# Side work of the second dense attention placed behind the tiles without weighted sums

## What was changed

The projections, the values, the turns of the input and of the output of the second attention change their places in the common order. They stood at the ends of groups of three tiles (behind tiles 8, 13, 16, 19 and 21 of a pair), and now stand behind tiles 9, 11, 12, 14 and 15, by a new generator `between`. The four output steps of a batch came as turn 0, projection 0, turn 1, projection 1, and now as turn 0, turn 1, projection 0, projection 1. The four projections of a batch lay in three places of one pair and one of the next, and are now two in each. "divide" keeps its place behind tile 10. The first attention keeps its order. `cost` is set and not used.

```diff
@@ norms @@
-                    if b and k in (1, 4):
-                        yield "xa", 2 * b + k // 4
-                    if b and k in (2, 5):
-                        yield "xt", 2 * b + k // 4
+                    if b and k in (1, 3):
+                        yield "xa", 2 * b + k // 3
@@ order @@
                                     if p and at < 9 and at % 2 == 0:
                                         yield "pv", p - 1, 3 + at // 2
+                                    yield from between(p, at)
                                 if k == 2 and p:
                                     yield "evac", p - 1
-                            if k == 3 and p:
+                            if first and k == 3 and p:
                                 yield "divide", p - 1
                             if mix and p and k % 2 == 0 and 4 * (p - 1) + k // 2 < NC + 4:
                                 yield "row", 4 * (p - 1) + k // 2
-                            yield from spread(p, k)
-                            if not first:
+                            if first:
+                                yield from spread(p, k)
+                            else:
                                 yield from norms(p, k)
@@ new @@
+                def between(p, at):
+
+                    b, i, cost = p // 8, p % 8, 0
+                    if at == 10 and p:
+                        yield "divide", p - 1
+                    if i == 0 and b and at in (11, 12, 14, 15):
+                        yield ("turn", "proj")[at > 13], b - 1, at - 14 if at > 13 else at - 11
+                        cost = 2
+                    if b + 1 < NB and i in (1, 2) and at in (9, 12):
+                        yield "qk", b + 1, i - 1, at // 12, 0
+                        yield "split", b + 1, i - 1, at // 12
+                        cost = 4
+                    if b + 1 < NB and i == 5 and at in (9, 12):
+                        yield "v", b + 1, at // 12
+                        cost = 4
+                    b = {0: 1, 7: 2, 15: 3}.get(p)
+                    if b and at in (9, 15):
+                        yield "xt", 2 * b + at // 15
+                        cost = 2
```

## The computation

```python
x = (sequence - mean) / jnp.sqrt(var + EPS) * ln_gamma + ln_beta
q = _split_heads(x @ Wq.T + bq)
k = _split_heads(x @ Wk.T + bk)
v = _split_heads(x @ Wv.T + bv)
scores = jnp.einsum('bhqd,bhkd->bhqk', q, k) / HEAD_DIM ** 0.5
scores = jax.nn.sigmoid(scores - mu) * jnp.exp(scores)
scores = scores / jnp.sum(scores, axis=-1, keepdims=True)
out = jnp.einsum('bhqk,bhkd->bhqd', scores, v)
out = out.transpose(0, 2, 1, 3).reshape(b, s, h * hd)
return out @ Wo.T + bo
```

## Where the time went without the edit

| what | value |
|---|---|
| time, median of 3 runs (lowest, highest) | 3975.39 us (3975.29, 3980.74) |
| profiled execution, span | 3981.0 us |
| TensorE matmul busy | 3298.0 us (83%) |
| VectorE busy | 2648.5 us (67%) |
| ScalarE busy | 2568.8 us (65%) |
| GpSimd busy | 1415.7 us (36%) |
| ScalarE in the tiles of the second attention (L671) | 931.6 us busy; 79.8 us idle before them, 73.7 us of it until TensorE's scores (L506) |
| VectorE products of the second attention (L822) | 577.6 us busy; 112.9 us idle before them |

### One profiled run, no edit

One profiled execution on the slowest core, in us unless ns is written; L12 is line 12 of the kernel. 1 busy time (PEld: TensorE's weight loads), 2 busy tenths in 40 slices (PEclk: granted clock), 3 DMA queues, 4 the chain that ended last, 5 costly groups with the idle time before them and its releaser, 6 DMA issues. The chain is left out here.

```text
span 3981.0 us, 53292 instructions
## 1 busy us (share of the span) xinstructions
PE 3298.0 (83%) x19900; PEld 1452.0 (36%) x19900; DVE 2648.5 (67%) x4288; ACT 2568.8 (65%) x4226; POOL 1415.7 (36%) x1418
## 2 busy tenths in 40 slices
PE   7989899999877777777777898889888999677777
PEld 4665222222211111111111566456654466323334
DVE  5235899999666666566565776467766423478887
ACT  2212777778889989899896787378743323325554
POOL 0530782010120110010001897189820442408886
PEclk9999999999978888888888999899988999888877
DMA  4121231110111000010100111011102022380001
GB/s 137 40 70 46 56 52 33 22 30 18 34 33 16 17 16 17 20 28 1 16 1 16 28 37 34 19 29 37 37 25 66 25 61 51 62 103 0 1 19 25
DMA packets 139703, 137.32 MB, mean 34 GB/s; under 512 B 41864, under 2 KB 104372, under 8 KB 139444
## 3 DMA queue, kind: packets, MB, share of 16 engines
q1 hardware_dynamic: 130420, 115.94, 13.5%
q0 software_dynamic: 8192, 16.79, 1.8%
q10 hardware_dynamic: 832, 1.18, 0.2%
HBM read 64.90 MB, written 33.82 MB: 25 GB/s over the span
## 5 line engine op out<-in xcount | busy, mean ns | idle before, releaser
L506 PE MATMUL PS<-t 50*128 50x512 bf16 (+2 forms) x3072 | 782.3, 428 | 290.8 <-ACT t L671 242.9
L671 ACT ACTIVATE t<-PS 128x1536 f32<-128x1536 f32 (+1 forms) x704 | 931.6, 1439 | 79.8 <-PE PS L506 73.7
L822 DVE TENSOR_TENSOR t<-t 128x1536 f32<-128x1536 f32 (+1 forms) x352 | 577.6, 1709 | 112.9 <-ACT t L671 112.8
L729 DVE TENSOR_REDUCE t<-PS 128x1 f32<-128x1024 f32 x512 | 602.7, 1218 | 49.3 <-PE PS L498 42.6
L652 ACT ACTIVATE t<-PS 128x512 f32<-128x512 f32 x1024 | 529.5, 605 | 129.0 <-PE PS L506 128.3
L591 PE MATMUL PS<-t 128*9 128x512 f32 x4096 | 574.1, 635 | 3.8 <-DVE t L822 1.6
L506 PEld LDWEIGHTS PS<-t 50*128 50x128 bf16 (+2 forms) x3072 | 156.1, 97 | 1063.8 <-ACT t L671 693.7
L1976 POOL TENSOR_TENSOR t<-t 128x512 f32<-128x512 f32 x128 | 159.8, 1269 | 559.0 <-ACT t L1841 557.5
L498 PE MATMUL PS<-t 48*128 48x512 bf16 x1024 | 339.8, 388 | 8.4 <-DVE t L729 5.2
L1301 POOL DMA_INDIRECT scr<-t x128 | 126.5, 988 | 303.8 <-DVE t L1292 140.8
L924 POOL CAST t<-t 128x512 bf16<-128x512 f32 x32 | 34.7, 1085 | 463.9 <-DVE t L749 461.9
(11 more groups left out here) (399 smaller groups left out, 6249.7 us busy)
## 6 DMA issues: line engine op xcount, KB each, us to landing
t<-scr SPq DMA_DIRECT2D x384, 64.0 KB
t<-t SPq DMA_DIRECT2D x128, 128.0 KB, 2.3
scr<-t SPq DMA_DIRECT2D x96, 128.0 KB, 1.8
t<-t SPq DMA_DIRECT2D x16, 512.0 KB, 11.6
scr<-t SPq DMA_DIRECT2D x2, 2560.0 KB
t<-scr SPq DMA_DIRECT2D x16, 320.0 KB, 3.9
scr<-t SPq DMA_DIRECT2D x16, 320.0 KB, 2.7
t<-t SPq DMA_DIRECT2D x68, 32.0 KB, 2.0
```

The source lines that it names most:

```text
L506: return e.op.matmul(PS[:, bk, :], Kx[p // 4 % 2][lo:lo + rows, j, kb * 128:kb * 128 + 128], Qx[p // 4 % 2][lo:lo + rows, j, hf * 512:hf * ...
L671: e.op.activation(dst, PS[:, bk:bk + nu, :], ACT.Sigmoid if gated(p, ps) else ACT.Exp, scale=S8).then_inc(*(AC if ps else PW).up((what, *i)))
L729: e.op.tensor_reduce(MX[p % 2][:, side, qc:qc + 1], PS[:, b0:b0 + 2, :].rearrange("p a n -> p (a n)"), AX, ALU.max).then_inc(*DV.up(("max" ...
L822: e.op.tensor_tensor(o, o, SGM[(11 * p + t) % 3][:, 0:nu, :], ALU.mult).then_inc(*DG.up((p, t)))
```

## Measured

Run time went up by 0.54%.

The changed kernel took 3999.01 us (median of 4 runs, 3993.18 to 4001.21) against 3975.68 us for the kernel before: a ratio of 1.0054 with a 95% interval of 1.0038 to 1.0069. It is slower by half a per cent. The profiled execution took 3993.18 us and was the fastest of the four, so its span lies only 10.4 us above that of before. From its first to its last tile the second attention, called the stage from here on, takes 1070.4 us in it, against 1053.1 us before: 17.3 us more. Outside this stage the changed trace is 7 us shorter than the one of before, in code that the change does not touch.

A forecast was written before the change was run, and what follows sets the result against it. ScalarE was taken to bound the second attention. Projections, values and input turns were to give back 7, 5 and 4 us, 16 us, the output's steps 0 to 3 us; forecast 3961 us, range 3947 to 3974.

The forecast's parts named there:

- the projections: Second attention: each stalls ScalarE 1.2 us beside a weighted sum, 0.1 us in a free place; 7 of 12 us taken back.
- TensorE's room: TensorE's spare time per two tiles in the second attention: 1.5 us without weighted sums, 0.45 us beside one of 1.05 us.
- a free place: Place among second-attention tiles where no weighted sum stands; a projection there should stall ScalarE by 0.1 us.
- The rival that came near by luck: VectorE, delayed by early second-half copies, falls three tiles behind: 4 us more in six pairs, 3983 us; chance of slower 0.07.
- the value steps: Second attention: each falls from 1.6 us to 0.5 us; 5 of the 6 us for six steps taken back.
- the turns: Turns of the input in the second attention: 4 of their 5 us of ScalarE idle time taken back.
- Its sum: Projections, value steps and turns of the input take back 7, 5 and 4 us: 16 us.
- The output's steps: One shared bank, emptied by VectorE between products: stalls 6 us a batch against 7 before, 0 to 3 us gained over three batches.

## Afterwards

### Why the prediction was wrong

**The outcome.** A gain of 14 us was predicted, 3961 us in a range up to 3974 us, and the kernel became 23 us slower, 3999 us. The main cause is where GpSimd's work fell. A pair of heads is 22 tiles, and VectorE's 11 products all lie in its second half. Each projection is followed by a split on GpSimd: two casts and two subtractions, 3.75 us when alone. The change put the second of two splits in a pair behind tile 12, beside VectorE's products. There it took 9.4 us, in each of six pairs, and stretched the 11 products of the pair from 18.8 to 21.5 us. With one wait added on GpSimd that held these six splits until the products were over, and nothing moved on another engine, the kernel took 3975.4 us, and the second attention (the stage below) 1043.9 us in place of 1070.4 us. The other way round, a wait that pushed three splits of the kernel before among the products cost it 15 us (3995.2 against 3980.2 us), with nothing else changed; 12.8 us of it stand in these three pairs and the ones behind them.

**The step that failed: the projections.** The prediction priced them by TensorE's room alone: a stall of 1.2 us beside a weighted sum, 0.1 us in a free place, 7 us taken back over twelve. By its own prices the sum would even have been 9 to 10 us, as three of the twelve stood in a free place already. The nine pairs that hold the projections or follow them grew by 18.6 us. What TensorE's room was to bring did come: with the splits out of the way these pairs fell from 295.6 us before to 289.5 us, 6.1 us, though that is a net figure. It has lost 0.7 us in each of six halves to the projection's copy on VectorE, and won some 1.5 us because the trace of before had stretched products (21.1 us) in pair 9, and 1.3 us because there ScalarE waited for scores at the start of pair 17. What was left out of the sum was the split, a term of 4.1 us for each of six pairs, 24.7 us.

**Two parts of that term.** In the second halves with the split it is 16.5 us, 2.7 us each: the delay of VectorE goes through to ScalarE whole. ScalarE's waits for VectorE went from 3.9 us to 27.6 us in the stage, and in the kernel with the late splits they were 11.7 us. VectorE's mean of 67% busy hides that its products start 1.67 us apart while ScalarE's tiles start 1.33 us apart, and that all 11 lie in one half. With three buffers between the two engines the second half of a quiet pair just fits: ScalarE waits no more than 0.2 us for VectorE in it. A projection's copy of 0.75 us lengthened it by 0.7 us, and the stretched products by 2.7 us.

The other 8.2 us, 1.4 us each, stand in the first halves of the pairs behind, which have no products. There ScalarE waited 0.9 to 1.3 us for the scores of the second tile, with the granted clock at its lower level of 1.2 GHz: over the first 4.66 us of pair 11 it was 0.51, and the weighted sum ahead of the scores took 1.90 us; with the late splits it was 1.00 and the sum took 1.04 us. TensorE was busy for 3.0 of the 5 us before the clock fell (at 1466.6 us), and for all of the last 4.6 us before it rose. The wait stood behind all six stretched halves and behind none with the late splits, but with the output's turns and projections alone put back in the changed kernel it also stood at the start of pair 8, with no split and unstretched products ahead of it. So the misplaced split brought it on here, and is not the only thing that can. How it moved the clock is open.

**The rival that came near by luck.** The prediction gave 0.07 to a slower kernel, and its strongest way there was 4 us in each of six pairs, through VectorE falling behind: 24 us, against 24.7 us measured. But it put this down to the copies early in the second half, and they cost 0.7 us each. The size was right for a cause that was wrong.

**How the two engines stretch each other.** GpSimd's casts took 2.02 to 2.07 us beside products and 0.61 us alone, its subtractions 2.55 us and 1.15 us, and the products beside them 2.16 and 2.71 us in place of 1.75 us. The Trainium skill, "SBUF — State Buffer", section "Who interferes with whom", states that a VectorE instruction with two SBUF inputs contends with a GpSimd instruction that reads SBUF, and that the lock is exclusive. The products have two SBUF inputs. By that rule the trace agrees: a cast that began 0.15 us after a product took 2.07 us, and the next product, begun 0.56 us before the cast ended, took 2.17 us. As a rule it would have made the place of the splits the first thing to price.

**The values and the turns of the input.** The prediction took back 5 us for the value steps and 4 us for the turns; the pairs concerned fell by 2.8 us and 3.2 us, and stay so in every kernel that keeps their new places. That part is right in kind, and the values were sized too large: the prediction's own prices, 1.6 us beside a weighted sum and 0.5 us in a free place, give 3 us for six steps of which three were free already. Its sum, 16 us and 0 to 3 us for the output, also stands above the 14 us of the forecast, without a reason given.

**The output's steps.** The turns and projections of a batch's output were to gain only 0 to 3 us over three batches, since they share one bank that VectorE empties between its products, with new stalls of 2.3, 3.0 and 0.8 us. The mechanism is there: ScalarE stalled for 3.22, 4.43 and 1.34 us in pair 8. The timeline of the changed kernel shows both links, the second turn and the second projection waiting for VectorE to empty the bank behind a product:

```profile
1380.04 0.68 DVE L870 COPY t<-PS 128x512 f32<-128x512 f32 x1
...
1380.78 1.11 PE L628 MATMUL PS<-t 128*128 128x128 f32 x4 [4.35 <-DVE t L870]
...
1382.89 4.22 ACT L691 ACTIVATE t<-PS 128x1536 f32<-128x1536 f32 x3 [3.22 <-PE PS L526]
...
1388.46 2.08 PE L635 MATMUL PS<-t 128*128 128x128 f32 x8 [2.84 <-DVE t L879]
...
1391.54 1.45 ACT L691 ACTIVATE t<-PS 128x1536 f32<-128x1536 f32 x1 [4.43 <-PE PS L526]
```

The stalls are 9.0 us in all where 6 us were forecast, and the gain was not there. The second halves of pairs 8, 16 and 24 took 64.8 to 64.9 us in the three traced kernels with the old places, and 67.9, 70.0 and 70.5 us in the three with the new ones: 3 to 6 us lost. The whole kernel does not show this. Putting these steps alone back in their old places left it at 3997.0 us with a stage of 1072.3 us, as the first halves of the pairs behind the output then waited 1.3 us each for scores at the lower clock, and so did pair 8, where nothing had been moved.

**What stays open.** The stage grew by 17.3 us in the traced execution and the median by 23 us. The traced execution was the fastest of its four, and the kernel before had a median of 3975.7 us in one set of runs and of 3980.2 us in another. The remaining 6 us is not assigned to anything. Nor is the reason known for which the granted clock fell when it did.

### What to carry to other kernels

When side work is moved to where one engine has room, follow its whole chain, and price what the next engines run at that moment. Here TensorE's room was real, and the piece behind it, on an engine only 36% busy, landed on the one half of a pair in which VectorE has none. A wait on a later event, put on the idle engine alone, was a cheap repair here: it made the same order 24 us faster than the changed kernel by the medians, and level with or slightly faster than the one before (ratio 0.9988, interval 0.9978 to 0.9997).

### What the runs showed of the hardware

The slowdown between GpSimd and VectorE is not always shared. In the trace of before, the split behind tile 16 of pair 17 began 0.15 us after a product, and its first cast, 0.61 us when alone, lasted until five products were over, while these ran at full pace (1.75 us each for the full ones):

```profile
1694.18 7.89 DVE L822 TENSOR_TENSOR t<-t 128x1536 f32<-128x1536 f32 x5
```

```profile
1694.33 8.21 POOL L924 CAST t<-t 128x512 bf16<-128x512 f32 x1 [11.96 <-DVE t L749]
```

It happened so in pairs 1 and 17 of before, with products of 18.7 us in the pair; in pair 9 of the same trace the cast began 0.57 us ahead of the product, took 0.61 us, and the two engines alternated from there, with products of 21.1 us. The same split began 0.09 to 0.57 us ahead and alternated in all three places in two more traces: that of the kernel before with three later splits held until among the products, and that of the changed kernel with the projections put back. In this place, who went first thus chose between a shut-out that cost the products nothing, though VectorE's next copy then waited 3.73 us for GpSimd, and an alternation that cost them 2.4 to 2.7 us. It is not the whole rule: casts of the second splits in the changed kernel also began 0.15 us after a product, waited for that one only, and then alternated. What tells the two apart was not found. The Trainium skill, "SBUF — State Buffer", section "SBUF: two separate sides", says that the one who starts first has the ports for the whole instruction and the other fully blocks; the cast blocked through five instructions goes beyond that, and here the measurement decides.

The wait at the start of a pair shows the granted clock's price. Behind a stretched half, at the lower of its two levels (0.51 over 4.66 us, against 1.00), a weighted sum took 1.90 us in place of 1.04 us, and the scores behind it came 1.33 us after ScalarE was ready for them.
